# Four weighted tiles of the first scan state, written by ScalarE from PSUM instead of by VectorE

**Profiler page.** The page is one execution under the profiler, slowest core; times in us unless marked ns, Lnnn a source line. Parts: engine busy times, 40 slices in busy tenths (PEclk is TensorE's granted clock), DMA queues, the critical chain, the costliest instruction groups (busy, mean ns, idle before and its releaser), DMA issues. The chain is left out here.

```text
span 4722.7 us, 67090 instructions
## 1 busy us (share of the span) xinstructions
PE 3907.4 (83%) x21236; PEld 2712.3 (57%) x21236; DVE 3130.6 (66%) x5034; ACT 2565.9 (54%) x3411; POOL 2168.3 (46%) x1376
## 2 busy tenths in 40 slices
PE   5899999788888888888888888888888856479998
PEld 5776666354455555555554555555546444368887
DVE  6444444323888888888889898888887989611111
ACT  3877677413656656657566566575565644222222
POOL 2000000002456465564564655645646557467786
PEclk8999999888898888988988889889888866689999
DMA  3456567741122112111221121112211111068886
GB/s 108 130 169 169 163 168 195 231 132 52 48 65 68 50 58 62 62 58 54 68 63 53 58 66 59 55 54 70 61 54 56 45 41 43 27 190 216 223 222 166
DMA packets 320338, 464.34 MB, mean 98 GB/s; under 512 B 32505, under 2 KB 200570, under 8 KB 309610
## 3 DMA queue, kind: packets, MB, share of 16 engines
q1 hardware_dynamic: 278314, 340.14, 24.5%
q0 software_dynamic: 41664, 119.73, 9.5%
HBM read 364.32 MB, written 106.73 MB: 100 GB/s over the span
## 5 line engine op out<-in xcount | busy, mean ns | idle before, releaser
L1105 POOL TENSOR_TENSOR m_dBx<-dtx,m_B 128x1024 f32<-128x1024 f32 x512 | 1205.6, 2359 | 1160.8 <-DVE m_h L1366 1159.8
L1366 DVE TENSOR_TENSOR_SCAN m_h<-bank,m_dBx 128x512 f32<-128x512 f32 x1024 | 1193.2, 1207 | 84.9 <-ACT bank L1579 55.2
L1579 ACT ACTIVATE bank<-m_dt,A 128x512 f32<-128x512 f32 x1024 | 695.0, 689 | 1002.9 <-DVE m_h L1366 1000.7
L1814 PE MATMUL bank<-ident,m_h 128*128 128x128 f32 x4096 | 681.5, 317 | 254.0 <-DVE m_acc L1379 234.4
L1814 PEld LDWEIGHTS bank<-ident,m_h 128*128 128x128 f32 x4096 | 548.4, 163 | 496.1 <-DVE m_h L1366 177.0
L1379 DVE SCALAR_TENSOR_TENSOR m_acc<-bank,m_CT,m_acc 128x512 f32<-128x512 f32 x960 | 668.3, 738 | 232.3 <-PE bank L1814 231.0
L1708 PE MATMUL bank<-f_xT,gu_w 128*128 128x512 f32 x1280 | 633.8, 643 | 3.7 <-issue 2.0
L1708 PEld LDWEIGHTS bank<-f_xT,gu_w 128*128 128x128 f32 x1280 | 258.7, 213 | 276.9 <-issue 265.2
L592 PE MATMUL t_bank<-t_T,t_V 128*16 128x128 f32 (+3 forms) x6144 | 398.5, 280 | 0.0
L1053 POOL MEMSET half<- 128x4 f32 x1 | 0.1, 102 | 815.8 <-issue 815.8
L592 PEld LDWEIGHTS t_bank<-t_T,t_V 128*16 128x16 f32 (+3 forms) x6144 | 314.8, 118 | 83.4 <-issue 78.8
(11 more groups left out here) (220 smaller groups left out, 5946.4 us busy)
## 6 DMA issues: line engine op xcount, KB each, us to landing
m_B<-b_rows SPq DMA_DIRECT2D x256, 256.0 KB, 3.3
t_T<-pad_coefficients SPq DMA_DIRECT2D x192, 304.0 KB, 3.6
gu_w<-in_gu_w SPq DMA_DIRECT2D x160, 256.0 KB, 3.7
convolved<-t_result SPq DMA_DIRECT2D x96, 256.0 KB, 2.4
t_conv<-convolved SPq DMA_DIRECT2D x96, 256.0 KB, 4.0
gated<-t_gated SPq DMA_DIRECT2D x96, 256.0 KB, 3.7
f_h<-gated SPq DMA_DIRECT2D x16, 1536.0 KB, 8.4
out<-f_x SPq DMA_DIRECT2D x32, 512.0 KB, 4.1
```

The lines of the kernel that those rows point to most:

```text
L1105: nc.gpsimd.tensor_tensor(m_dBx[:, part, :], dtx[:, part, :], m_B[:, n % 2, :].unsqueeze(1).to_broadcast([P, HALF, L]), ALU.mult)\
L1366: nc.vector.tensor_tensor_scan(m_h[n % 2][:, j, :], decay_bank[k % RING_A][:, :], m_dBx[:, j, :], 0.0, ALU.mult, ALU.add).then_inc(scanned, 1)
L1579: nc.scalar.activation(decay_bank[k % RING_A][:, :], m_dt[r][:, j, :], ACT.Exp, scale=A[:, j, n:n + 1])\
L1814: last = nc.tensor.transpose(ph.psum("h", n, i)[:, j * P:(j + 1) * P], m_h[n % 2][:, j, i * P:(i + 1) * P], ident[:, :])
```

**Starting point.**

- time, median of 3 runs: 4722.37 us (4721.66 to 4725.47)
- the profiled execution's own time: 4724.49 us
- its span in the profile: 4722.7 us
- mean granted TensorE clock: 0.891 of full speed

**Computes.**

```python
dt = softplus(dt_r @ W_dt + b_dt)
dA = exp(einsum('bld,dn->bldn', dt, A))
dBx = einsum('bld,bln->bldn', dt, Bm) * xs[..., None]

def step(h, inp):
    dA_t, dBx_t, C_t = inp
    h = dA_t * h + dBx_t
    y = einsum('bdn,bn->bd', h, C_t)      # sum over the 16 states, weighted with C
    return (h, y)
...
y = y + xs * D
y = y * silu(res)
out = y @ W_out
```

**Change tried.** For state 0, the product of the turned state with its column of C goes into `m_acc` by an `activation` (Identity, with the column as scale) on ScalarE, in its program at n = 1, behind the decays of that half. VectorE's `accumulate` starts with state 1, in its program at n = 2. Two waits are added: ScalarE waits for the turning back of the previous sequence's sum before it writes the first tile, and VectorE's scan at n = 2 waits until TensorE has read the first state's `m_h`, since both use the same buffer.

```diff
--- before.py
+++ after.py
@@ -1360,6 +1360,8 @@
 
             def scan(seq, n, q):
                 dve.wait_ge(dBx_done, (seq * N + n) * 2 + q + 1)
+                if n == 2 and q == 0:
+                    dve.wait_ge(ph.ready, ph.done(seq, "h", 0, NT - 1))
                 for j in range(q * HALF, (q + 1) * HALF):
                     k = n * NB + j
                     dve.wait_ge(dA_done, seq * N * NB + k + 1)
@@ -1369,15 +1371,9 @@
             def accumulate(seq, r, n, i):
                 dve.wait_ge(ph.ready, ph.done(seq, "h", n, i))
                 state, weight = ph.psum("h", n, i)[:, :], m_CT[r][:, i, n:n + 1]
-                if n == 0:
-                    if i == 0:
-                        pt.wait_read(dve, seq + 1, "CT")
-                    nc.vector.tensor_scalar(m_acc[:, i, :], state, weight, None, ALU.mult)\
-                        .then_inc(ph.free("h", n, i), 1)
-                else:
-                    ph.wait_read(dve, seq, "h", n - 1, i)
-                    nc.vector.scalar_tensor_tensor(m_acc[:, i, :], state, weight, m_acc[:, i, :],
-                                                   ALU.mult, ALU.add).then_inc(ph.free("h", n, i), 1)
+                ph.wait_read(dve, seq, "h", n - 1, i)
+                nc.vector.scalar_tensor_tensor(m_acc[:, i, :], state, weight, m_acc[:, i, :],
+                                               ALU.mult, ALU.add).then_inc(ph.free("h", n, i), 1)
 
             def add_skip(seq, r, j):
                 dve.wait_ge(xs_done, (seq + 1) * NB)
@@ -1478,7 +1474,7 @@
                         for i in (2 * q, 2 * q + 1):
                             if n == 0 and d:
                                 accumulate(t - 3, 1 - r, N - 1, i)
-                            if n and s:
+                            if n > 1 and s:
                                 accumulate(t - 2, r, n - 1, i)
                         between(2 * n + q)
 
@@ -1578,6 +1574,13 @@
                     act.wait_ge(dt_done, 2 * seq + j // HALF + 1)
                 nc.scalar.activation(decay_bank[k % RING_A][:, :], m_dt[r][:, j, :], ACT.Exp, scale=A[:, j, n:n + 1])\
                     .then_inc(dA_done, 1)
+
+            def first_state(seq, r, i, turned):
+                act.wait_ge(ph.ready, ph.done(seq, "h", 0, i))
+                if turned and i == 0:
+                    act.wait_ge(ph.ready, ph.done(seq - 1, "y", NB - 1))
+                nc.scalar.activation(m_acc[:, i, :], ph.psum("h", 0, i)[:, :], ACT.Identity, scale=m_CT[r][:, i, 0:1])\
+                    .then_inc(ph.free("h", 0, i), 1)
 
             def silu(seq, j):
                 act.wait_ge(pt.ready, pt.done(seq, "g", j))
@@ -1675,6 +1678,9 @@
                         if b and at == 2 * N - 1:
                             for k in range(RING_A):
                                 decay(t - 1, 1 - r, k, not s)
+                        if s and n == 1:
+                            for i in (2 * q, 2 * q + 1):
+                                first_state(t - 2, r, i, d)
                         if b:
                             scan_inputs(at)
                         if d:
```

**Outcome.** Run time stayed within half a per cent, down by 0.27%.

| | median | range | runs |
|---|---|---|---|
| before | 4723.2 us | 4721.66 to 4727.34 | 7 |
| after | 4709.61 us | 4704.98 to 4712.96 | 7 |

The ratio is 0.9973, with a 95% interval of 0.9963 to 0.9982: 13.6 us faster, 0.3%, where 32 us were forecast. The profiled execution after has a span of 4708.6 us and a mean granted TensorE clock of 0.889.

A forecast was written before the change was run, and what follows sets the result against it. In the scan stage's second state VectorE was taken to set the pace, with short stretches in which TensorE and GpSimd do. 2.0 us a sequence, 16 x 2.0 = 32 us, gave 4722 - 32 = 4690 us, between 4674 and 4711.

The forecast's parts named there:

- the moved writes: Second state (n = 1) of each sequence: four tile writes go from VectorE to ScalarE, 2.7 us there, which should not become the limit.
- the chain from the second half-scan of this state: At n = 1, without the first pair of writes and its wait, scan, GpSimd's product, gate and output product come 2.0 us earlier.
- 2.0 us a sequence, 16 x 2.0 = 32 us: Scan stage, second state: only the chain's 2.0 us counts in each of 16 sequences, taking 4722 us to 4690 us.
- the second pair of a sequence's writes: Behind the scan feeding the chain: its 1.4 us only brings VectorE sooner to tiles TensorE owes; if counted, about 48 to 54 us.
- hold up the decays behind them: ScalarE's in-order queue: next decays stuck behind writes waiting for transposes, gain lost plus 16 us, 4738 us; slower by over 0.2%: 0.05.
- the likeliest case: Whole kernel: the expected time of 4690 us; chance of faster by over 0.2%: 0.84.

**Why the prediction was right in direction and wrong in size.**

The change took four tile writes of 744 ns in a sequence from VectorE and gave them to ScalarE. It made the kernel 13.6 us faster (4723.2 to 4709.6 us); 32 us were forecast. The main cause is TensorE's granted clock. A full turn of the pipeline has four sequences at work, and behind the scan's output product TensorE goes on to the mixture of experts of another sequence; its first gate/up tile is four products. Moved 2.0 us forward in the turn, this tile ran partly at 1.2 GHz (mean granted clock 0.68 instead of 1.00) and took 5.38 us instead of 3.68 us in 12 of 13 full turns. In the turn read line by line that gave back 1.7 us of the 2.0 us at once, and the other 0.3 us went in later products that took longer. Over eleven full turns TensorE was busy for 13.6 us longer with the same products (1718.5 to 1732.1 us). With one added product, whose result nobody reads, put into each of TensorE's two idle places ahead of that tile (0.88 and 0.83 us), it took 3.68 us and the changed kernel 4672.2 us; the kernel before, filled in the same way, took 4719.5 us. So with this tile at the full clock in both, the kernels lie 47 us apart (36 us with two products at each place), and 13.6 us where it loses its clock in the changed one.

Point by point:

- That the moved writes take 0.68 us on ScalarE and don't limit it: right. They measured 681 ns (678 ns forecast from another read of PSUM), and with 60 of the 64 reduced to one column the changed kernel took 4712.9 us, no better than 4709.6 us.
- That the chain from the second half-scan of this state over GpSimd's product and gate to TensorE's output product moves up by 2.0 us: right. In the turn read, each of its links moved by 2.0 us, and TensorE's idle time ahead of the output product fell from 2.37 to 0.34 us.
- "I therefore count 2.0 us a sequence, 16 x 2.0 = 32 us": this is the step that failed. It took the work behind the output product at the durations that it had before, and these grew: 3.68 to 5.38 us in the first gate/up tile. Eleven full turns from turn 3 to turn 14 took 2064.80 us before and after, a gain of nothing where 22 us were counted; what the traces show of a gain lies in the first turn with a scan (3.6 us) and in the last four turns of the pipeline (6.5 us).
- That the second pair of a sequence's writes brings nothing: not shown. In the turn read, VectorE's later weighted sum came 2.0 us earlier, no more than the chain, and waited for TensorE for 1.79 us instead of 1.49 us, as forecast. But with one unread product at each of the two places the kernels lay 47.2 us apart, 2.95 us a sequence, as much as all four writes (48 us). A part of this is again the clock: in eleven full turns, 29.7 us apart, TensorE was busy for 14.5 us less with the same products (the tenth gate/up tile took 3.84 us on average in the changed kernel, and 4.49 us in the kernel before). How much is the second pair and how much the clock was not separated.
- That ScalarE's writes, waiting for TensorE, could hold up the decays behind them, which VectorE's scans need, and cost 16 us: it did not happen. ScalarE waited 52.8 us ahead of these writes, but the scans' waits for decays are 56.5 us in the trace after and 55.2 us before.
- The range of 4674 to 4711 us held the time, at its edge; the likeliest case was 20 us off. That the range held it is luck: the gain did not come in the full turns, on which the count rested.

The Trainium skill, page "TensorE: Matmul & The Clock Gate", section "A second HAM failure mode: psum-queue depth-cycling", says that short idle times of TensorE between groups of products can be frequent enough to make its clock swing between its two levels. The trace after agrees: with 0.88 and 0.83 us of idle time and the router's narrow products (128x16) ahead of it, the tile had 0.68 of the clock; with the two places filled it had 1.00. The trace before shows that such idle times need not lower it: the tile had 1.00 there.

What stays open: the same idle times and router products stood ahead of the tile in the kernel before, where the clock held. The runs show that filling them keeps the clock up, and not why 2.0 us earlier in the turn made the difference; nor why the loss equals the gain so closely that a full turn stays at 187.7 us. Nor is holding the clock in this tile enough by itself: with two unread products at each place it took 3.68 us, and the eleven turns took 2064.87 us all the same. That this is the 1.7 us by which those products overfill the idle time is worked out from their durations; no run separates it from the clock in the rest of the turn.

**What to carry to other kernels.**

Here the released chain ended in TensorE's work, and the gain upstream was lost where that work lost its clock. After such a change, compare the duration of the same products ahead of and behind the gain, and the granted clock of that stretch, before blaming a queue. Where TensorE idles shortly in front of a dense group, as for 0.88 and 0.83 us here, unread products that just fit into the idle time are a cheap test. Here they were worth 37 us in the changed kernel; twice as many, which did not fit, brought nothing (4710.4 us). Run the filler on the kernel before as well, or its effect cannot be told from the change's.

**What the hardware showed that was not expected.**

- In the changed kernel, filling idle times of 0.88 and 0.83 us ahead of a few narrow products decided whether the next products took 3.68 us or 5.38 us. The mean granted clock of the whole run hardly shows it: 0.891 before, 0.889 after, 0.898 for the changed kernel with one product at each place.
- More work on an engine made the kernel faster: 4709.6 us became 4672.2 us with one added product at each place, and 4710.4 us with two.
- Eleven full turns took 2064.80 us before and after (187.7 us each), although 2 us a turn had been taken out of the chain that led to the output product. They took 2064.87 us in the changed kernel with two products at each place and 2064.93 us in the kernel before with one, and 2035.2 us in the changed kernel with one.
